# A decoder layer on one core: the second feed-forward pass with its sigmoid level tiles shared out 3 to 3 between GpSimd and VectorE

**Profiler page.** One profiled execution on the slowest core, in us unless ns is written; L12 is line 12 of the kernel. 1 busy time (PEld: TensorE's weight loads), 2 busy tenths in 40 slices (PEclk: granted clock), 3 DMA queues, 4 the chain that ended last, 5 costly groups with the idle time before them and its releaser, 6 DMA issues. The chain is left out here.

```text
span 2393.1 us, 63025 instructions
## 1 busy us (share of the span) xinstructions
PE 2320.0 (97%) x21818; PEld 1499.6 (63%) x21818; DVE 2038.1 (85%) x3663; ACT 1283.5 (54%) x2063; POOL 804.0 (34%) x1339
## 2 busy tenths in 40 slices
PE   6999999999999999999998799999999899989999
PEld 4677777777777777777775344444444344458888
DVE  6888888888888888888888788889999999986665
ACT  4455555555555555555554477758888544443332
POOL 4444444444444444444444122214555300000000
PEclk9999999999999999999999899999999999999999
DMA  3111111111111111111110377768889898999996
GB/s 104 44 43 42 42 42 42 41 41 41 42 42 42 42 42 42 42 42 42 42 43 28 123 268 265 270 237 255 289 289 288 278 314 303 303 330 341 335 335 244
DMA packets 165053, 361.50 MB, mean 151 GB/s; under 512 B 17419, under 2 KB 57931, under 8 KB 165016
## 3 DMA queue, kind: packets, MB, share of 16 engines
q1 hardware_dynamic: 141128, 293.11, 37.3%
q10 hardware_dynamic: 23888, 67.91, 7.1%
HBM read 184.79 MB, written 176.16 MB: 151 GB/s over the span
## 5 line engine op out<-in xcount | busy, mean ns | idle before, releaser
L1802 PE MATMUL ps<-R,wh 128*128 (+1 forms) x2304 | 698.3, 381 | 9.1 <-DVE R L1495 4.2
L1802 PE MATMUL ps<-R,wl 128*128 (+1 forms) x1152 | 438.9, 381 | 0.0
L1802 PEld LDWEIGHTS ps<-R,wh 128*128 128x128 f16 x2304 | 225.9, 98 | 302.5 <-issue 22.5
L1877 PE MATMUL ps<-wh,R 128*128 128x256 f16 x1536 | 253.6, 274 | 3.7 <-DVE R L1657 3.7
L1877 PE MATMUL ps<-wl,R 128*128 128x256 f16 x768 | 210.3, 274 | 0.0
L597 DVE TENSOR_REDUCE mtile<-ps 128x16 bf16<-128x1280 f32 x128 | 190.9, 1492 | 11.6 <-PE ps L939 11.5
L1802 PEld LDWEIGHTS ps<-R,wl 128*128 128x128 f16 x1152 | 113.2, 98 | 129.8 <-issue 1.7
L1749 ACT ACTIVATE uq<-ps,sc 128x1024 int16<-128x1024 f32 x96 | 106.8, 1113 | 143.3 <-PE ps L1802 134.4
L358 POOL TENSOR_TENSOR ve<-mv,epst 128x2 f32<-128x2 f32 x192 | 38.2, 199 | 430.3 <-DVE mv L501 430.3
L1764 ACT ACTIVATE R<-R 128x1024 f16<-128x1024 int16 x96 | 94.4, 1046 | 155.3 <-PE ps L1877 145.1
L805 ACT ACTIVATE expT<-ps 128x512 f32<-128x512 f32 x320 | 163.7, 605 | 2.2 <-PE ps L963 1.5
(11 more groups left out here) (238 smaller groups left out, 5416.7 us busy)
## 6 DMA issues: line engine op xcount, KB each, us to landing
gate_scratch<-gs ACTq DMA_DIRECT2D x96, 512.0 KB, 3.0
product_scratch<-gs SPq DMA_DIRECT2D x96, 512.0 KB, 4.0
R<-product_scratch SPq DMA_DIRECT2D x96, 512.0 KB, 6.5
gf<-gate_scratch SPq DMA_DIRECT2D x48, 512.0 KB, 4.6
gs<-gate_scratch SPq DMA_DIRECT2D x48, 512.0 KB, 4.7
level_scratch<-gz SPq DMA_DIRECT2D x96, 256.0 KB, 3.2
xf<-level_scratch SPq DMA_DIRECT2D x96, 256.0 KB, 3.3
xin<-in_x SPq DMA_DIRECT2D x64, 256.0 KB, 2.6
```

The costliest lines, as they stand in the source:

```text
L1802: last = te.matmul(o, lhs[:, w, col:col + P], tokens(n, k, part), start=(k == 0 and q == 0), stop=(k == KC - 1 and q == 2))
L1877: last = te.matmul(o, lhs[par][:, c0:c0 + P], rhs[:, 2, w0:w0 + D], start=(k == 0 and q == 0), stop=(k == FT - 1 and q == 2))
```

**Old kernel.**

| what | value |
|---|---|
| time, median of 3 runs | 2393.23 us (2392.45 to 2394.83) |
| the profiled execution: its time, its span | 2394.81 us, 2393.1 us |
| busy over the span: TensorE, VectorE, ScalarE, GpSimd | 97%, 85%, 54%, 34% |
| 1700 to 1750 us (second pass): TensorE, VectorE, ScalarE, GpSimd busy | 49.50, 50.00, 42.16, 26.32 us of 50 |
| 1900 to 1950 us (product pass): the same | 50.00, 47.61, 21.93, 0.00 us of 50 |
| DMA engines, 1700 to 1750 us | 91% busy, 290 GB/s |
| granted clock of TensorE, 1500 to 1850 us | 1.00 |

**Reference program.**

```python
def act_qdq(x):                      # one scale for the whole tensor
    qmax = 2.0 ** (ACT_BITS - 1) - 1.0
    scale = jnp.maximum(jnp.max(jnp.abs(x)) / qmax, 1e-12)
    return jnp.clip(jnp.round(x / scale), -qmax - 1.0, qmax) * scale

def fixed_qdq_u16(x):                # the sigmoid's levels
    scale = 1.0 / 65536.0
    return jnp.clip(jnp.round(x / scale), 0.0, 65535.0) * scale
...
x = act_qdq(x)
up = act_qdq(x @ lpbq_dequant(w_up).T)
gate = act_qdq(x @ lpbq_dequant(w_gate).T)
sig = fixed_qdq_u16(jax.nn.sigmoid(gate))
gate = act_qdq(gate * sig)
o = act_qdq(gate * up)
return o @ lpbq_dequant(w_down).T
```

**Change tried.** For each pair of chunks, GpSimd makes the levels of tile 2 of the even chunk and of tiles 1 and 2 of the odd one (three, before: two), and VectorE the levels of tiles 0 and 1 of the even chunk and of tile 0 of the odd one (three, before: four). The counts that the other engines wait for follow. GpSimd does a small add (`ready`) on a column of its own ahead of each tile.

```diff
--- before.py
+++ after.py
@@ -1262,7 +1262,7 @@
         tu = sb("tu", [P, 1], U16)
         tp = sb("tp", [P, 1], F32)
         below = sb("below", [P, 1], F32)
-        ready = sb("ready", [P, 1], F32)
+        ready = sb("ready", [P, 2], F32)
         flag = sb("flag", [P, 1], I32)
 
         done, v_pm, p_t = sem("f_done"), sem("f_pm"), sem("f_pt")
@@ -1321,12 +1321,12 @@
 
             return uq[j][:] if par else gq[j][:]
 
-        def levels_taken(eng, n, j):
-
-            if j < 2:
-                eng.wait_ge(v_q, 2 * n + j + 1)
+        def levels_taken(eng, j, par, i):
+
+            if j == 0 or (j == 1 and not par):
+                eng.wait_ge(v_q, 3 * i + (3 if par else j + 1))
             else:
-                eng.wait_ge(g_q, n + 1)
+                eng.wait_ge(g_q, 3 * i + (j + 1 if par else 1))
 
         def two_by_two(eng, end, chunk):
 
@@ -1394,7 +1394,7 @@
 
             def up_chunk(n, par, use):
                 for j in range(NP):
-                    levels_taken(sp, n - 2, j)
+                    levels_taken(sp, j, par, use - 1)
                     load_gate(n, j, par)
                     store_level(n - 2, j)
 
@@ -1462,17 +1462,18 @@
                 low_part(i * 2, 0)
                 low_part(i * 2 + 1, 1)
 
-            def third_levels(n, par, use):
-
-                gp.wait_ge(a_s, n * NP + 3)
-                if not (isinstance(n, int) and n < 1):
-                    gp.wait_ge(v_z, (n - 1) * NP + 3)
-                nc.gpsimd.tensor_tensor(ready[:], xmax[:, 0:1], xmax[:, 0:1], ALU.add)
-                nc.gpsimd.tensor_scalar(sq[2][:], gate_tile(2, par), 65536.0, 65535.0, ALU.mult, ALU.min).then_inc(g_q, 1)
-
-            third_levels(0, 0, 0)
-            third_levels(1, 1, 0)
-            two_by_two(gp, NCH, third_levels)
+            def pool_levels(n, par, use):
+
+                for j in ((1, 2) if par else (2,)):
+                    gp.wait_ge(a_s, n * NP + j + 1)
+                    if not (isinstance(n, int) and n < 1):
+                        gp.wait_ge(v_z, (n - 1) * NP + j + 1)
+                    nc.gpsimd.tensor_tensor(ready[:, j - 1:j], xmax[:, 0:1], xmax[:, 0:1], ALU.add)
+                    nc.gpsimd.tensor_scalar(sq[j][:], gate_tile(j, par), 65536.0, 65535.0, ALU.mult, ALU.min).then_inc(g_q, 1)
+
+            pool_levels(0, 0, 0)
+            pool_levels(1, 1, 0)
+            two_by_two(gp, NCH, pool_levels)
 
         @block.vector
         def _(dve):
@@ -1512,8 +1513,8 @@
                     dve.wait_ge(v_z, (n - 1) * NP + j + 1)
                 vec.tensor_scalar(sq[j][:], gate_tile(j, par), 65536.0, 65535.0, ALU.mult, ALU.min).then_inc(v_q, 1)
 
-            def gate_level(n, j, par):
-                levels_taken(dve, n, j)
+            def gate_level(n, j, par, i):
+                levels_taken(dve, j, par, i)
                 if not (isinstance(n, int) and n < 1):
                     dve.wait_ge(st_z[j], 16 * n)
                 vec.scalar_tensor_tensor(out=gz[j][:], in0=sq[j][:], scalar=sc[:, CS:CS + 1], in1=gate_integers(j, par),
@@ -1571,10 +1572,10 @@
 
             def levels_and_maximum(m, par, use):
                 for j in range(NP):
-                    if j < 2:
+                    if j < (1 if par else 2):
                         sigmoid_levels(m, j, par)
                     up_maximum((m + 2) * NP + j, j)
-                    gate_level(m, j, par)
+                    gate_level(m, j, par, use)
 
             levels_and_maximum(0, 0, 0)
             levels_and_maximum(1, 1, 0)
@@ -1583,19 +1584,18 @@
             vec.tensor_reduce(pm[:, 3:4], umax[:], AX.X, ALU.max).then_inc(v_pm, 1)
             sigmoid_levels(NCH - 2, 0, 0)
             sigmoid_levels(NCH - 2, 1, 0)
-            gate_level(NCH - 2, 0, 0)
+            gate_level(NCH - 2, 0, 0, NCH // 2 - 1)
             dve.wait_ge(p_t, 7)
             vec.tensor_reduce(pt[0:1, 3:4], ps[0:1, 7, 0:P], AX.X, ALU.max).then_inc(v_pm, 1)
-            gate_level(NCH - 2, 1, 0)
+            gate_level(NCH - 2, 1, 0, NCH // 2 - 1)
             dve.wait_ge(p_t, 8)
             c = scale_of(dve, done, c, ps[:, 7, P:P + 1], AU, SU, KU)
             c = times(dve, done, c, KU, sc[:, KU:KU + 1], sc[:, AU:AU + 1])
             assert c == 18
             sigmoid_levels(NCH - 1, 0, 1)
-            gate_level(NCH - 2, 2, 0)
-            sigmoid_levels(NCH - 1, 1, 1)
+            gate_level(NCH - 2, 2, 0, NCH // 2 - 1)
             for j in range(NP):
-                gate_level(NCH - 1, j, 1)
+                gate_level(NCH - 1, j, 1, NCH // 2 - 1)
 
             def reduce_product(u, j):
                 dve.wait_ge(v_p, u + 1)
```

**Outcome.** Run time stayed within half a per cent, down by 0.25%.

| | before | after |
|---|---|---|
| median of 15 runs | 2393.71 us (2389.93 to 2397.35) | 2387.64 us (2385.47 to 2392.26) |
| ratio | | 0.9975, 95% interval 0.9968 to 0.9982 |
| profiled execution: span | 2393.1 us | 2383.8 us |
| second pass, first level tile to the reduce of all `umax` | 1623.3 to 1870.3: 246.9 us | 1620.7 to 1862.8: 242.2 us |
| from there to the reduce of all `pmax`, the end of the product pass | to 2129.9: 259.6 us | to 2120.1: 257.2 us |

The kernel is faster by 0.25%, which is 6.1 us between the medians and 4.3 to 7.7 us by the interval. The two profiled executions differ by 9.3 us, but 2.7 us of that had gone by before the first level tile, where nothing was changed. The two parts that the change touches give 4.8 + 2.4 = 7.1 us before rounding, inside the interval. These parts come from one profiled execution of each kernel.

The account below looks back on a forecast made before the run. The prediction took VectorE to bound the second pass. It summed -9 us from the removed level tiles, +0.5 for GpSimd's lateness and +1 behind the loop to -7.5 us, giving 2386 us, between 2383 and 2391 us.

Parts of the forecast that it names:

- this term: Second pass, odd chunks 1 to 29: one VectorE level tile less in each, 15 x 0.60 = 9.0 us less.
- TensorE, at 15.46 us for a pair, would not take over: Second pass: VectorE's shortened pair of 15.78 us stays above TensorE's 15.46 us, taken from its matmul pace in the product pass.
- this term of the sum, 0.5 us: Second pass: GpSimd's hand-overs lose 0 to 0.3 us a pair, 0 to 4.5 us, likeliest under 1 us; summed as +0.5.
- The 8.5 us of work: Odd chunk, second pass: GpSimd's two small adds and two tiles, 2 x (0.57 + 3.70) us, just fit in 8.73 us.
- the sign: Behind the loop: two GpSimd tiles follow chunk 30's, ending some 2 to 3 us later; TensorE loses about 1 us.
- The slower case: Second pass: GpSimd tiles of 4.76 us throughout, 1.9 us late in 15 pairs, 20 us net, 2413 us; chance of slower 0.05.

**Why the prediction held in its sum, and where two of its steps did not.**

The prediction was 2386 us, in a range of 2383 to 2391; the changed kernel took 2387.64 us, 6.1 us less than before (ratio 0.9975, 0.9968 to 0.9982). In what follows a level tile is one `sq`, the multiplication behind it is `gz`, and `umax` is VectorE's maximum of a tile in PSUM.

**The main cause.** The second pass is bound by VectorE's fixed order, and the change takes one level tile out of every odd chunk. With VectorE's tile taken out and GpSimd's third tile not made at all (that part of the computation left out), the pass took 237.9 us in place of 246.9, and the kernel 2384.56 us in place of 2394.36. The 9.0 us are 15 odd chunks times the 0.60 us that such a tile holds VectorE. The prediction had this term, place and size.

**VectorE stays the bound.** It was said that TensorE, at 15.46 us for a pair, would not take over. It did not: a pair of chunks ran in 15.77 us when GpSimd's third tile was left out, with VectorE busy 50.00 us of 50. There was little to spare, as TensorE was busy 50.00 of 50 there as well and made 232 to 234 matmuls, which is the 15.46 us pace.

**What GpSimd takes back was mis-sized.** The prediction let GpSimd's two tiles in a row just fit, 8.5 us of work in 8.73 us with next to nothing for the hand-overs, and put the likeliest loss under 1 us, with 4.5 us as the most. The pair takes 16.05 us and not 15.78, and the pass 4.3 us more than with GpSimd's third tile left out. So this term of the sum, 0.5 us, was the step that failed.

The 8.5 us of work came true by luck, from two wrong prices. The two small adds were taken at 0.57 us each and took 0.19. The two tiles were taken at 3.70 us each, the median of before; the first took 3.62 and the second 4.56. That tile starts 0.19 us after VectorE has begun a `gz`, and ends 3.48 us after the end of that `gz`: 1713.68 + 3.48 = 1717.16 us. When it was made to start behind the `gz`, it took 3.62 us. What did not fit was the hand-overs: from the `gz` that frees the buffer (end at 1708.29 us) to the one that needs the last tile (start at 1717.20) there are 8.91 us, of which 8.56 are work and 0.35 gaps between instructions. VectorE would have started that `gz` 0.13 us earlier.

The other half is a cost on VectorE that the sum did not have: a `gz` that starts 0.7 us after a GpSimd tile takes 1.41 us in place of 1.27. These 0.13 and 0.14 us, in 15 pairs, are 4.05 of the 4.3 us.

The Trainium skill, SBUF — State Buffer, Who interferes with whom, says that a VectorE instruction with two SBUF inputs contends with a GpSimd instruction that reads SBUF, and that a reduce does not. The traces agree: `gz` has two SBUF inputs and is stretched, to 1.41 us, while a `umax` beside a starting tile keeps its 1.21 us. The same section has whoever comes first hold the shared pair of ports for the whole instruction. For a GpSimd tile that came first the traces measure otherwise: in the kernel before, VectorE runs a `gz` in 1.27 us and a level tile in 0.68 us, 0.9 and 2.1 us into a tile of 3.70 us. Only what falls into about the first 0.8 us of a tile is held up.

**Behind the loop the sign was wrong.** Two GpSimd tiles in a row at the end were to cost TensorE about 1 us; the part from the end of the loop to the end of the product pass got 2.4 us shorter in the trace. The argument was right for the tile itself: with the last chunk's tile alone handed to GpSimd, this part got 2.6 us longer, 262.2 in place of 259.6 us. Two things came on top that the prediction did not have.

The first is where GpSimd's small add fell. Before, and with the last chunk alone changed, it took 2.5 us, held up by two level tiles and a `gz` of VectorE in a row; in the changed kernel it took 0.73 us, as it got through between the two level tiles. With that, and with first tiles of 3.97 and 3.62 us in place of 4.76 and 4.49, three tiles ended as early as two had: the last one 13.9 us after the loop's end, against 14.1 before and 17.2 with the last chunk alone changed. The add starts within 0.06 us of VectorE's level tiles in all six kernels; it took 0.73 us in the two where GpSimd makes three level tiles of six that are used, 2.5 us in the three where it makes two in the loop, and 1.33 us where its third tile is made from constant data. What lets it through was not settled.

The second is TensorE's clock; with its waits it accounts for the 2.4 us. The waits for `pt` and `uq` fell from 4.4 to 3.3 us: ScalarE's first `uq` came 9.4 us after the loop's end in place of 10.8, and TensorE itself got there 1.4 us later than before. And its second stretch at a granted clock of 0.50 (1.2 GHz) is gone, 3.4 us long before, about 1.7 us of work; in the first it worked 1.2 us longer, 0.6 us of work. Together that is 2.2 us. With GpSimd's third tile left out, the add took 2.53 us as before, and still this part was 1.6 us shorter, again without a second stretch at 0.50.

That the wait of 2.2 us brought the second fall of the clock is not shown: with the last chunk alone changed, a wait of 1.9 us had no fall behind it and one of 2.0 us had. Nor is it shown that each execution has these falls: the mean clock of the changed kernel's 15 executions lies between 0.988 and 0.992, and its slowest execution has the lowest. The timed interval alone, 4.3 to 7.7 us, leaves up to 3 us for this part beside the 4.8 us of the pass.

**The sum.** Predicted -9.0 + 0.5 + 1 = -7.5 us; traced -9.0 + 4.3 - 2.4 = -7.1 us; timed -6.1 us (-4.3 to -7.7). The two missed steps, 3.8 us too little lost in the pass and 3.4 us too much behind it, nearly cancelled, and that was luck. The slower case, GpSimd at 4.76 us in every tile, did not come: in the loop only the second tile of the odd chunk is slowed, and to 4.56 us.

**What the two halves are worth.** The removal from VectorE alone makes the kernel 10 us faster (0.9958). GpSimd's third tile alone, from constant data, into a buffer that nobody reads, with VectorE's four kept, makes it 14 us slower (1.0060). Added up they would be slower by about 4 us, and together they are faster by 6: the VectorE tile that goes is the very one that GpSimd's tile holds up, 1.52 us in place of 0.68.

**What to carry to other kernels.**

An instruction taken out of an engine without gaps is worth the distance from its start to the next start, times how often it runs; but give the engine that takes it over a price by what runs beside it, not by its median. Where two instructions collide depends on which is at its start: look at what VectorE begins within the first 0.8 us of each GpSimd tile, and put a maximum that reads PSUM there; here it kept its 1.21 us. When a chain fits with 0.2 us to spare, add up its hand-overs too: here they took 0.35 us. And where TensorE stands still for microseconds, read the granted clock behind the wait as well as the wait.

**What the runs showed of the hardware that was not expected.**

- A GpSimd level tile of 128x1024 values that starts while VectorE runs a `gz` or a level tile ended 3.48 to 3.50 us after the end of that instruction in the four cases read (tiles of 4.56, 4.76, 4.49 and 3.97 us; elsewhere 3.62 to 3.70 us).
- Such a tile then holds VectorE up in its turn: a level tile of VectorE that came next took 1.52 us in place of 0.68, and a `gz` 2.06 us in place of 1.27. Later in the same GpSimd tile VectorE ran at its usual times, `gz` in 1.27 us.
- A one-column add on GpSimd took 0.19 us beside a `umax`, 0.51 to 0.57 us when it met a level tile of VectorE, and, when it met two of them and a `gz` in a row, 0.73 us in two kernels, 1.33 us in one and 2.47 to 2.53 us in three.
- GpSimd busy for 40 us of 50 in place of 26 slowed no VectorE instruction in the pass but those at the start of a tile: the other `gz` took 1.27 to 1.28 us, `umax` 1.21 to 1.22 us, as before.
- TensorE's granted clock fell to 0.50 for 3.4 us, 0.7 us after TensorE had gone on from a wait of 2.2 us, in the kernel before. Behind waits of 0.5 to 1.0 us in three others it stayed at 1.00, and behind one of 1.9 us as well.
